# Column numbers and a key mask moved to PSUM, and one bank of pairs instead of two

### What does this kernel compute?

```python
edge_index = jnp.stack([src, dst])
edge_index_t = jnp.stack([src, dst], axis=1)
h = jnp.maximum(_layernorm(x, axis=-1), 0.0)
# layer 0: row = src, col = dst, self loops of weight 1 appended
deg = segment_sum(w, row); dinv = rsqrt(deg)
out = segment_sum((dinv[row] * w * dinv[col])[:, None] * (h @ kernel)[col], row)
x = x + relu(out + bias)
h = jnp.maximum(_layernorm(x, axis=-1), 0.0)
# layer 1: sums of h and of edge_attr over src and over dst, divided by the counts
msg_fwd = concat([h[heads], edge_attr]) @ W_fwd + b_fwd     # added up at tails
msg_back = concat([h[tails], edge_attr]) @ W_back + b_back  # added up at heads
x = x + _layernorm(leaky(agg / cnt) + h) * gamma + beta
```

### What does the change do?

Two 128x128 float32 tiles, the column numbers (`d.iota`) and the mask (`d.from_me`), are copied once at the start of the pass into PSUM bank 5. The one-hots of sums and the masked compares read them from there. The pairs, which took banks 4 and 5 in turn, take bank 4 alone, so a batch of pairs waits for the copy of the batch just before it.

```diff
-        pair_bank, turn_bank, prod_bank = d.bank[4:6], d.bank[6], d.bank[7]
+        pair_bank, const_bank, turn_bank, prod_bank = d.bank[4], d.bank[5], d.bank[6], d.bank[7]
+        iota_c, from_me_c = (const_bank[:, k * P:(k + 1) * P] for k in range(2))
...
-                nc.vector.tensor_tensor(sum_hot[:], d.iota[:].unsqueeze(1).to_broadcast([P, J, P]), rec[:, h, 2, :].unsqueeze(2).to_broadcast([P, J, P]),
+                nc.vector.tensor_tensor(sum_hot[:], iota_c.unsqueeze(1).to_broadcast([P, J, P]), rec[:, h, 2, :].unsqueeze(2).to_broadcast([P, J, P]),
                                         ALU.is_equal).then_inc(sum_ready, 1)
...
-                nc.vector.scalar_tensor_tensor(same[:, j, :], key_p[:, h, :, j], pat_f[:, j:j + 1], d.from_me[:],
+                nc.vector.scalar_tensor_tensor(same[:, j, :], key_p[:, h, :, j], pat_f[:, j:j + 1], from_me_c,
                                                ALU.is_equal, ALU.mult, accum_out=later[:, j:j + 1]).then_inc(same_ready, 1)
...
-            nc.vector.tensor_copy(numbers[:], d.iota[:]).then_inc(numbers_ready, 1)
-            dve.wait_ge(numbers_ready, 1)
+            nc.vector.tensor_copy(iota_c, d.iota[:]).then_inc(const_ready, 1)
+            nc.vector.tensor_copy(from_me_c, d.from_me[:]).then_inc(const_ready, 1)
+            nc.vector.tensor_copy(numbers[:], d.iota[:]).then_inc(const_ready, 1)
+            dve.wait_ge(const_ready, 3)
...
-                at_least(pe, pair_copied, BATCHES * k + n - 1)
+                at_least(pe, pair_copied, BATCHES * k + n)
...
-                        last = nc.tensor.matmul(pair_bank[at][:, c * HH:(c + 1) * HH], lo_hot[:, go % 2, q, :], hi_w[:, go % 2, m, q, :], start=(m == 0), stop=(m == 2))
+                        last = nc.tensor.matmul(pair_bank[:, c * HH:(c + 1) * HH], lo_hot[:, go % 2, q, :], hi_w[:, go % 2, m, q, :], start=(m == 0), stop=(m == 2))
...
-                nc.scalar.copy(to, pair_bank[n % 2][:, 0:PB * HH].rearrange("p (c k) -> p k c", c=PB)).then_inc(pair_copied, 1)
+                nc.scalar.copy(to, pair_bank[:, 0:PB * HH].rearrange("p (c k) -> p k c", c=PB)).then_inc(pair_copied, 1)
```

More of the change, by code:

```diff
@@ L741, in first_layer @@
         turns, load_turns = sem("turns"), sem("load_turns")
-        numbers_ready, twos_ready, hot_ready, hi_ready = sem("numbers_ready"), sem("twos_ready"), sem("hot_ready"), sem("hi_ready")
+        const_ready, twos_ready, hot_ready, hi_ready = sem("const_ready"), sem("twos_ready"), sem("hot_ready"), sem("hi_ready")
         pair_ready, pair_copied = sem("pair_ready"), sem("pair_copied")
```

### What did one profiled run look like?

One profiled execution on the slowest core, in us unless ns is written; L12 is line 12 of the kernel. 1 busy time (PEld: TensorE's weight loads), 2 busy tenths in 40 slices (PEclk: granted clock), 3 DMA queues, 4 the chain that ended last, 5 costly groups with the idle time before them and its releaser, 6 DMA issues. The chain is left out here.

```text
span 4402.1 us, 100368 instructions
## 1 busy us (share of the span) xinstructions
PE 3390.4 (77%) x30529; PEld 2833.3 (64%) x30529; DVE 3169.3 (72%) x8051; ACT 1843.2 (42%) x4498; POOL 3040.5 (69%) x1812
## 2 busy tenths in 40 slices
PE   1454599888889888889803499889888898889945
PEld 1344587777777777777703377767767677777635
DVE  6999888888888888878614776666666666666427
ACT  1021355545555555555404144444444444444513
POOL 2666488888888888888820688778777777777210
PEclk9989899999999999999956599999999999999977
DMA  9991587777777777777786555455445555554861
GB/s 162 279 217 16 128 142 140 139 140 135 135 141 139 141 136 135 137 135 141 129 131 120 105 84 85 75 78 82 77 77 78 84 77 80 77 83 72 97 124 30
DMA packets 682054, 504.19 MB, mean 115 GB/s; under 512 B 308854, under 2 KB 593920, under 8 KB 679754
## 3 DMA queue, kind: packets, MB, share of 16 engines
q0 software_dynamic: 260032, 176.60, 36.6%
q1 hardware_dynamic: 421475, 320.75, 29.9%
HBM read 283.43 MB, written 240.12 MB: 119 GB/s over the span
## 5 line engine op out<-in xcount | busy, mean ns | idle before, releaser
L1643 POOL DMA_INDIRECT gcn_sums<-shared,ds_to_i x752 | 1309.1, 1741 | 542.5 <-ACT shared L1895 327.6
L813 POOL DMA_INDIRECT gcn_sums<-fl_sums,fl_to_i x864 | 1459.3, 1689 | 290.9 <-DMA gcn_sums<-fl_sums,fl_to_i 151.9
L1850 PE MATMUL bank<-ds_counts,ds_parts 128*128 128x256 bf16 x3675 | 605.5, 278 | 0.0
L1039 ACT COPY fl_sums<-bank 128x256 f32<-128x256 f32 x864 | 324.7, 376 | 641.8 <-DMA gcn_sums<-fl_sums,fl_to_i 303.6
L1919 ACT COPY ds_turned<-bank 128x1024 bf16<-128x1024 bf16 (+1 forms) x325 | 313.1, 963 | 613.4 <-PE bank L1835 520.7
L1883 ACT CAST ds_counts<-bank 128x392 bf16<-128x392 f32 x800 | 382.9, 490 | 225.9 <-PE bank L1794 206.4
L1870 PE MATMUL bank<-ds_turned,ds_now 128*128 128x512 bf16 (+1 forms) x1950 | 463.7, 375 | 0.0
L851 DVE SCALAR_TENSOR_TENSOR fl_same<-fl_key_b,fl_pat,from_me 128x128 f32<-128x128 bf16 x864 | 375.5, 447 | 117.0 <-PE bank L967 93.1
L1779 DVE TENSOR_TENSOR src_sums<-src_sums,bank 128x512 f32<-128x512 f32 (+1 forms) x325 | 213.2, 656 | 278.8 <-PE bank L1870 274.2
L966 PE MATMUL bank<-fl_pay,fl_same 128*128 128x128 f32 x1728 | 350.9, 285 | 66.7 <-issue 38.1
L1812 PE MATMUL bank<-shared 128*128 128x128 f32 x1504 | 306.8, 308 | 115.1 <-DVE attr_sums L1696 87.1
(11 more groups left out here) (254 smaller groups left out, 7101.6 us busy)
## 6 DMA issues: line engine op xcount, KB each, us to landing
fl_attrs<-in_edge_attr SPq DMA_DIRECT2D x108, 512.0 KB
shared<-in_edge_attr SPq DMA_DIRECT2D x186, 256.0 KB
fl_rel_b<-dst_offset SPq DMA_DIRECT2D x108, 256.0 KB
fl_key_b<-src_key SPq DMA_DIRECT2D x108, 256.0 KB
gcn_sums<-zeros SPq DMA_DIRECT2D x40, 640.0 KB
shared<-src_key SPq DMA_DIRECT2D x94, 256.0 KB
gcn_sums<-fl_sums,fl_to_i POOLq DMA_INDIRECT x864
near<-src_float SPq DMA_DIRECT2D x1, 12892.0 KB
```

The source lines that it names most:

```text
L813: nc.gpsimd.indirect_dma_start(out=d.tab_gcn[j % K], out_offset=bass.IndirectOffsetOnAxis(ap=to_i[:, (GPI * kk + gi) % 4, j:j + 1], axis=0 ...
L1039: nc.scalar.copy(sums[:, h, j, :], sum_bank[j % 2][:, 0:2 * F]).then_inc(staged, 1)
L1643: nc.gpsimd.indirect_dma_start(out=d.tab_gcn[j % K].rearrange("n (two f) -> (n two) f", two=2), out_offset=bass.IndirectOffsetOnAxis(ap=to ...
L1850: ins = nc.tensor.matmul(row_bank[:, 0:2 * P], parts[:, tile, s, :], counts[:, h, tile, :, :].rearrange("p b q -> p (b q)"), start=(tile = ...
```

### How fast was the old version?

| | us |
|---|---|
| median of 3 runs | 4395.79 |
| lowest and highest | 4393.73, 4401.21 |
| the profiled execution | 4403.89 |
| its span | 4402.1 |
| TensorE matmul busy in the span | 3390.4 (77%) |
| VectorE busy | 3169.3 (72%) |
| GpSimd busy | 3040.5 (69%) |
| ScalarE busy | 1843.2 (42%) |

### What was expected?

GpSimd's scatters were taken to bound the first layer's pass. Savings on VectorE lay off the path, the copies cost under a microsecond and the bank wait was hidden: sum 0, so 4394 us, range 4376 to 4408 us.

### What happened to the run time?

The kernel needs nearly the same time, 0.47% less.

The changed kernel took 4372.86 us (median of 5 runs, 4368.67 to 4383.92) against 4393.86 us (median of 5 runs, 4391.84 to 4401.21) for the kernel before: a ratio of 0.9953 with a 95% interval of 0.9936 to 0.9970. Timed again on another occasion, it took 4371.95 us against 4396.06 us, a ratio of 0.9936 (0.9923 to 0.9950). It is faster by about half a per cent, some 21 to 24 us. (The ratios are estimates over all runs and differ a little from the quotients of the medians, 0.9952 the first time and 0.9945 the second; both lie in the intervals. The two profiled executions, 4403.89 and 4383.92 us, were each about 10 us longer than the median of their kernel.)

What follows compares the result with a forecast made beforehand.

Steps and rivals of the forecast that it cites:

- GpSimd sets the pace: First layer's pass: 864 GpSimd scatters with the idle time before them make 1459.3 + 290.9 = 1750 us of the span.
- only shorter scatters pay: First layer's pass: VectorE and TensorE have gaps, so GpSimd's queue first absorbs their savings; only shorter scatters gain.
- VectorE's compare of the sums doesn't lengthen scatters: First layer's pass: a scatter takes 1.56 us beside the big compare and 1.56 us with VectorE finished.
- the excess of 110 us: Scatters' 1689 over 1560 ns, about 110 us over the pass; likely from loads arriving at a group's start, untouched.
- The rival on the faster side: Part of the scatters' 110 us comes from VectorE's SBUF reads, a fifth goes: 4374 us; faster by over 0.2%, chance 0.26.
- that one pair of rows: Timeline evidence: one scatter beside the compare of the sums, one after VectorE had finished, both 1.56 us.
- VectorE's own times: Compare of 1024 columns 1220 ns, masked compare 447 ns; neither gets fewer elements.
- the 50 ns that were allowed for: If a PSUM operand took 50 ns from each masked compare, VectorE would save 43 us, off the path.
- VectorE's two commonest float32 operations: The operations the change keeps from reading a second operand out of SBUF while GpSimd works.
- the single bank costs nothing: TensorE's next batch of pairs waits for ScalarE's 0.48 us copy, with 3.0 us left over; late copies hidden by buffers.

### Why was the prediction wrong?

No change was forecast, 4394 us, and the kernel took 4372.86 us, below the range's end of 4376. The main cause of the gain is that scatters no longer wait for the compare of the sums: with the column numbers alone in PSUM the kernel took 4373.93 us against 4396.06, 22 us of the 24 us that the full change gained beside it.

- **That GpSimd sets the pace, and that only shorter scatters pay, was right.** The pass shrank by 21.2 us from first to last scatter, and the scatters' busy time by 20.3 us, while VectorE's compare kept its 1.22 us. The idle time ahead of the scatters stayed, 290.9 and 290.0 us. That a saving on another engine alone would have been lost is argued; no run here tests it.
- **That VectorE's compare of the sums doesn't lengthen scatters was the step that failed.** It was read from one scatter of 1.56 us beside a compare of 1.22 us. That scatter had started first, at 1517.33 us, and the compare at 1517.85. The order of the two starts decides: of the scatters of the kernel before, the 32 that started while the compare ran took 2.15 us on average, each 1.43 us plus what was left of the compare, and cost 18.8 us together. With the numbers in PSUM 35 such scatters took 1.56 us each. An overlap had been looked for where the order of starts should have been.
- **That the excess of 110 us belongs to arriving loads was argued, and was wrong for nearly all of it.** The excess is what the scatters took beyond 1.56 us each. Of the 108.6 us of it between 500 and 2140 us of the kernel before, 107 us fell on scatters that started while VectorE ran one of these: 38.1 us on the spread compare (once a group, 1,024 columns, one bfloat16 tensor against a column of scalars), 22.0 on the multiply that weighs the one-hots of pairs, 18.8 on the compare of the sums, 15.4 on the one-hots of pairs and 13.1 on the masked compares. The change moves an operand of the compare of the sums and of the masked compares only. Scatters that started beside none of them cost about 1 us, so hardly anything is left for loads.
- **The rival on the faster side was named with the right mechanism and the right size.** It had the excess come in part from VectorE's reads of SBUF and a fifth of it go, which gave 4374 us. The fifth wasn't worked out from rows, so that its size came out is in part luck. With a chance of 0.26 it was given too little weight, since nothing but that one pair of rows spoke against it.
- **VectorE's own times were right.** The compare of the sums goes from 1220 to 1218 ns and the masked compare from 447 to 442 ns, less than the 50 ns that were allowed for. Only the word that these are VectorE's two commonest float32 operations was off: the compare of the sums runs 108 times, the sum into `gcn_t` 338 times.
- **That the single bank costs nothing was right.** With the single bank of pairs alone, and numbers and mask read from SBUF, the kernel took 4398.22 us, a ratio of 1.0005 with an interval of 0.9993 to 1.0018. In the kernel after nothing of note waits for ScalarE's copies of pairs, as the waits around that line show:

```profile
L1056 ACT COPY fl_mat<-bank x416: 485/485/512, 486.9 to 2118.0; 128x392 f32<-128x392 f32 x139
...
who waited for it (us, times):
  PEld bank L979: 1.0, 4
  PE bank L979: 0.2, 1
```

The Trainium skill, page "SBUF — State Buffer", section "Who interferes with whom", states that a VectorE instruction with two inputs in SBUF contends with a GpSimd instruction that reads SBUF, as its second input comes through the interface that the two share. This case's traces agree: two inputs in SBUF held a scatter to the compare's end in 32 cases of 32 in the kernel before, one of them in PSUM in none of 35 in the kernel after.

### What carries over to other kernels?

Where GpSimd issues indirect DMAs back to back, look for scatters that are longer than the shortest, and sort them by the VectorE instruction that was already running when they started; overlap in general, or one pair of rows, tells nothing. If duration minus what was left of that instruction is a constant, the scatter waits for its end. For a compare of two SBUF tensors, moving the constant one to PSUM freed the scatters: they had cost 18.8 us, and the kernel gained 22 us. Take such a sum as a guide and not as a promise, since the scatters move: with only the mask in PSUM, those that started during the compare of the sums cost 26.9 us instead of 18.8, and those beside the spread compare 8.8 instead of 38.1. Start with the long instructions: the operand of 108 compares of 1.22 us gave four times what the operand of 864 masked compares of 0.44 us gave by itself, 22 against 5.5 us.

### What did the runs show of the hardware?

- A scatter started during a VectorE compare with both tensor inputs in SBUF lasts 1.43 us plus what is left of the compare (32 cases, standard deviation 0.01 us). Alone it lasts 1.56 us, so by this difference it needs what the compare holds from about 1.56 - 1.43 = 0.13 us after its own start, and waits for it there. The multiply that weighs the one-hots, with two bfloat16 inputs in SBUF, fits that: of the 108 scatters over 1.6 us that had one running 0.13 us after their start, 103 lasted 1.435 us plus what was left of it, within 0.02 us.
- Not so the other way for the compare of the sums: 99 of the 108 in the kernel before started during a scatter, and all 108 took between 1211 and 1227 ns. The same section of the Trainium skill's page "SBUF — State Buffer" has whoever issues first hold the shared pair for the whole instruction in the two-port case; here a scatter that had started first held no compare of the sums up measurably.
- The spread compare can be slowed. Of 108 in the kernel before, 12 took 1.36 to 1.40 us and the others at most 1.24; each of the 12 had started 0.50 to 0.56 us after a scatter that itself took 1.98 to 2.02 us. With the mask alone in PSUM 32 took 1.30 to 1.37 us. Why isn't shown. The kernel before, near 1036 us:

```profile
1035.93 1.98 POOL L813 DMA_INDIRECT gcn_sums<-fl_sums,fl_to_i  x1 [0.30 <-issue]
...
1036.44 1.39 DVE L856 TENSOR_SCALAR fl_spread_hot<-fl_rel_b,part 128x1024 f32<-128x1024 bf16 x1
```

- One SBUF tensor input can be enough. The spread compare reads one bfloat16 tensor and a column of scalars, and a scatter that started during it took 1.44 us plus what was left of it (47 cases, standard deviation 0.01 us). The kernel before, near 1200 us:

```profile
1199.96 1.19 DVE L856 TENSOR_SCALAR fl_spread_hot<-fl_rel_b,part 128x1024 f32<-128x1024 bf16 x1
...
1200.15 2.44 POOL L813 DMA_INDIRECT gcn_sums<-fl_sums,fl_to_i  x1 [0.30 <-issue]
```

- In these rows 1199.96 + 1.19 - 1200.15 = 1.00 us were left, and 2.44 us is 1.44 more. That cost 38 us before and 38 us after. No run here moved an operand of the spread compare, but where the scatters start matters: with one bank of pairs alone 22 of them started during it and cost 16.8 us, with the mask alone in PSUM 14 and 8.8 us.
- A float32 sum of an SBUF tile and a PSUM bank of 512 columns held up no scatter of the kernel before: 99 started during one, the longest took 1.58 us.
